# Graph attention layer: the query projection merged with keys and values, its rows scattered inside that stage

## The edit

Keys, values and queries are projected in one stage: 75 products in place of 50 and 25, and the query rows replace the normalised rows in `H2`. The ranks by target (class `Ranks`) are counted before the normalisation and finished behind it, with the one small matmul in the last PSUM bank of the projection. GpSimd scatters the 5 query tiles of a chunk as soon as the chunk is done, while the next chunk is projected. The buffer `targets` is cleared in the sort stage at the start of the program, by five stores of 128 x 1,280 floats. The store of `kept` is issued in the projection stage, on the same queue ahead of the stores of keys and values. The packed rows are read back at the head of `attend`, in five transfers that are issued ahead of the tables of the first batch; ScalarE copies the leading part by chunk, VectorE subtracts it, and TensorE waits for all five before its first product with `pick`. The function `pack` is gone.

```diff
+    K.targets = dram("targets", (NT * EP, D))
...
+                sp.wait_ge(blanked, 1)
+                for b in range(0, NT, CHUNK):
+                    sp.dma_start(K.targets.rearrange("(b r) n -> r b n", r=EP)[:, b:b + CHUNK, :], blank[:, :, :]).then_inc(stored, 16)
...
-                sp.wait_ge(stored, 16 * 11)
+                sp.wait_ge(stored, 16 * (11 + NT // CHUNK))
...
+                pool.memset(blank[:, :, :], 0.0).then_inc(blanked, 1)
...
+class Ranks:
+    def __init__(self, K, S, side):
+        self.K, self.side = K, side
+        self.has, self.incl, self.rank, self.far = (S.sb("r_" + x, [P, NT]) for x in ("has", "incl", "rank", "far"))
+        self.to = S.sb("r_to", [P, NT], i32)
+        self.counted, self.summed, self.ready = (S.sem("r_" + x) for x in ("c", "s", "rdy"))
+        self.scattered = S.indirect("r_sc")
+
+    def count(self, dve, link):
+        link(dve.tensor_single_scalar(self.has[:, :], self.K.count[self.side][:, :], 0.0, ALU.is_gt))
+        dve.tensor_tensor_scan(self.incl[:, :], self.has[:, :], self.has[:, :], 0.0, ALU.add, ALU.bypass).then_inc(self.counted, 1)
+
+    def add_up(self, pe, earlier):
+        pe.wait_ge(self.counted, 1)
+        pe.matmul(earlier, self.K.before[0:P, 0:P], self.incl[:, NT - 1:NT], start=True, stop=True).then_inc(self.summed, 1)
+
+    def finish(self, dve, link, earlier):
+        rank, far = self.rank, self.far
+        dve.wait_ge(self.summed, 1)
+        link(dve.tensor_copy(far[:, 0:1], earlier))
+        link(dve.tensor_scalar(rank[:, :], self.incl[:, :], far[:, 0:1], -1.0, ALU.add, ALU.add))
+        link(dve.tensor_scalar(far[:, :], self.has[:, :], -float(FAR), float(FAR), ALU.mult, ALU.add))
+        link(dve.tensor_tensor(rank[:, :], rank[:, :], far[:, :], ALU.max))
+        dve.tensor_copy(self.to[:, :], rank[:, :]).then_inc(self.ready, 1)
+
+    def scatter(self, pool, rows, t):
+        pool.indirect_dma_start(self.K.targets, bass.IndirectOffsetOnAxis(ap=self.to[:, t:t + 1], axis=0), rows[:, t, :], None,
+                                bounds_check=NT * EP - 1, oob_is_err=False).then_inc(self.scattered, 16)
+
+
-def project(K, name, src, weights, biases, tables, score=None, own=None, into=None, head_bias=None, bounds=None, norm=None):
+def project(K, name, src, weights, biases, tables, score=None, own=None, into=None, head_bias=None, bounds=None, norm=None, rank=None):
...
-    wide = [D] if into is not None else [table.shape[1] for table in tables]
+    tables = tables or [None] * M
+    wide = [D if table is None else table.shape[1] for table in tables]
+    leave = [m for m in range(M) if tables[m] is not None]
...
-        res = [] if into is not None else [[S.sb(f"res{i}{m}", [P, CHUNK, wide[m]]) for m in range(M)] for i in range(2)]
+        res = [{m: S.sb(f"res{i}{m}", [P, CHUNK, wide[m]]) for m in leave} for i in range(2)]
...
+        if rank is not None:
+            ranks, kept = Ranks(K, S, rank), S.sem("kp")
+            earlier = Y[BANKS - 1][:, 0:1]
+        per_chunk = 16 * len(leave)
         loads = 16 * (M + sum(b is not None for b in biases) + (score is not None) + (head_bias is not None))
...
+                if rank is not None:
+                    sp.wait_ge(normed.ready, CH)
+                    sp.dma_start(nodes(K.kept), K.H[:, :, :]).then_inc(kept, 16)
+                for c in range(CH if leave else 0):
                     tiles = slice(c * CHUNK, (c + 1) * CHUNK)
                     sp.wait_ge(ready, (c + 1) * CHUNK * M)
-                    for m in range(M):
+                    for m in leave:
                         sp.dma_start(nodes(tables[m])[:, tiles, :], res[c % 2][m][:, :, :]).then_inc(stored[c % 2], 16)
-                if into is None:
+                if rank is not None:
+                    sp.wait_ge(kept, 16)
+                if leave:
...
+                if rank is not None:
+                    pool.wait_ge(ranks.ready, 1)
+                    for c in range(CH):
+                        pool.wait_ge(ready, (c + 1) * CHUNK * M)
+                        for t in range(c * CHUNK, (c + 1) * CHUNK):
+                            ranks.scatter(pool, into, t)
+                    pool.wait_ge(ranks.scattered, 16 * NT)
...
+                if rank is not None:
+                    ranks.add_up(pe, earlier)
...
+                        if rank is not None and u == BANKS - 1:
+                            pe.wait_ge(ranks.ready, 1)
...
+                if rank is not None:
+                    rank_link = S.link(dve, "r_l")
+                    ranks.count(dve, rank_link)
                 if normed is not None:
                     normed.compute(dve, S.link(dve, "n_l"))
+                if rank is not None:
+                    ranks.finish(dve, rank_link, earlier)
                 dve.wait_ge(loaded, loads)
...
-                    to = into[:, t, :] if into is not None else res[c % 2][m][:, j, 0:D]
+                    to = res[c % 2][m][:, j, 0:D] if m in leave else into[:, t, :]
...
-def pack(K, name, side, src, packed):
...
-            @block.sync
-            def _(sp):
-                sp.dma_start(nodes(K.kept), K.H[:, :, :]).then_inc(kept, 16)
-                sp.wait_ge(zeroed, 1)
-                for b in range(0, NT, CHUNK):
-                    sp.dma_start(rows.rearrange("(b r) n -> r b n", r=EP)[:, b:b + CHUNK, :], zeros[:, :, :]).then_inc(cleared, 16)
-                sp.wait_ge(scattered, 16 * NT)
-                for b in range(0, NT, CHUNK):
-                    sp.dma_start(src[:, b:b + CHUNK, :], rows.rearrange("(b r) n -> r b n", r=EP)[:, b:b + CHUNK, :]).then_inc(in_, 16)
-                sp.wait_ge(kept, 16)
-
-            @block.gpsimd
-            def _(pool):
-                pool.wait_ge(cleared, 16 * NT // CHUNK)
-                pool.wait_ge(to_ready, 1)
-                for t in range(NT):
-                    pool.indirect_dma_start(rows, bass.IndirectOffsetOnAxis(ap=to[:, t:t + 1], axis=0), src[0:P, t, :], None,
-                                            bounds_check=NT * EP - 1, oob_is_err=False).then_inc(scattered, 16)
-
...
-                dve.wait_ge(in_, 16 * NT // CHUNK)
-                link(dve.tensor_copy(packed[0][:, 0:NT, :], src[:, :, :]))
-                link(dve.tensor_tensor(packed[1][:, 0:NT, :], src[:, :, :], packed[0][:, 0:NT, :].bitcast(fp32), ALU.subtract))
...
-def attend(K, name, a, packed, kv, side):
+def attend(K, name, a, kv, side):
...
+        packed = [S.sb(f"packed{x}", [EP, NT + 1, D], fp32r) for x in "lr"]
...
+        def block_rows(x, c):
+            return packed[x][:, c * CHUNK:(c + 1) * CHUNK, :].bitcast(fp32)
...
                 sp.dma_start(We[:, :], a["L1_gnn_We"]).then_inc(we_in, 16)
+                for c in range(NT // CHUNK):
+                    sp.dma_start(block_rows(1, c), K.targets.rearrange("(b r) n -> r b n", r=EP)[:, c * CHUNK:(c + 1) * CHUNK, :]).then_inc(rows_in[c], 16)
...
                     project_(0, h)
+                pe.wait_ge(split, NT // CHUNK + 2)
...
+                for c in range(NT // CHUNK):
+                    act.wait_ge(rows_in[c], 16)
+                    act.activation(packed[0][:, c * CHUNK:(c + 1) * CHUNK, :], block_rows(1, c), ACT.Copy).then_inc(led, 1)
...
+                for part in packed:
+                    dve.tensor_scalar(part[:, NT, :], over(K.ones[:, 0:1], [EP, D]), 0.0, None, ALU.mult).then_inc(split, 1)
                 dve.wait_ge(column_ready, 2)
                 picks(0)
+                for c in range(NT // CHUNK):
+                    dve.wait_ge(led, c + 1)
+                    dve.tensor_tensor(packed[1][:, c * CHUNK:(c + 1) * CHUNK, :], block_rows(1, c), block_rows(0, c), ALU.subtract).then_inc(split, 1)
...
-        packed = [S.sb(f"packed{x}", [EP, NT + 1, D], fp32r) for x in "lr"]
-        SN = Stage(K, "an_")
-        with SN.ctx:
-            H2 = SN.sb("H2", [EP, NT, D])
-            project(K, "a2_", H2[0:P], [a["L1_gnn_W" + c] for c in "kv"], [a["L1_gnn_b" + c] for c in "kv"], [kv[:, 0:D], kv[:, D:]],
-                    head_bias=a["L1_gnn_be"], norm=(K.X, H2[0:P], a["L1_gnn_ln1_g"], a["L1_gnn_ln1_b"], K.H, True))
-            Q = H2
-            project(K, "ap_", H2[0:P], [a["L1_gnn_Wq"]], [a["L1_gnn_bq"]], None, into=Q[0:P])
-            pack(K, "ar_", 1, Q, packed)
-        attend(K, "a3_", a, packed, kv, (0, 56, 120))
+        H2 = S.sb("H2", [P, NT, D])
+        project(K, "a2_", H2, [a["L1_gnn_W" + c] for c in "kvq"], [a["L1_gnn_b" + c] for c in "kvq"], [kv[:, 0:D], kv[:, D:], None],
+                head_bias=a["L1_gnn_be"], norm=(K.X, H2, a["L1_gnn_ln1_g"], a["L1_gnn_ln1_b"], K.H, True), into=H2, rank=1)
+    attend(K, "a3_", a, kv, (0, 56, 120))
```

More of the change, by code:

```diff
@@ L290, in sort_edges @@
         ends = S.sb("ends", [1, 2])
+        blank = S.sb("blank", [EP, CHUNK, D])
         keysP = {t: S.ps(f"keys{t}", [128, 2 * C]) for t in "TN"}
@@ L296, in sort_edges @@
```

(23 more changed lines are left out.)

## The computation

```python
xn = _layernorm(x, ln1_g, ln1_b)
q = (xn @ Wq + bq).reshape(n, H, DH)
k = (xn @ Wk + bk).reshape(n, H, DH)
v = (xn @ Wv + bv).reshape(n, H, DH)
ep = ef @ We + be
scores = jnp.einsum('ehd,ehd->eh', q[dst], k[src] + ep[:, None, :]) * scale * ew
attn = segment_softmax(scores, dst)
out = segment_sum(attn[:, :, None] * v[src], dst)
x = x + alpha * (out @ Wo + bo)
```

## Baseline

| What | us |
|---|---|
| median of 3 runs (lowest, highest) | 6318.16 (6308.97, 6327.38) |
| the profiled execution's own time, its span | 6310.46, 6308.7 |
| TensorE, VectorE, ScalarE, GpSimd busy | 4232.6, 3775.0, 1675.1, 3007.6 |
| VectorE's products of keys and values, first start to last start | 2750.72 to 2798.01 |
| VectorE's products of the queries | 2823.42 to 2847.34 |
| GpSimd's 25 scatters of query rows, 1.19 us each (median) | 2886.3 to 2922.4 |
| packed rows read back (5 transfers), first issued to last landed | 2926.25 to 2938.64 |
| VectorE's split of the rows, 3.49 us and 6.83 us | 2938.64 to 2948.99 |
| GpSimd's 49 builds of its half of `pick` in `attend` | 2961.8 to 3729.0 |

### One profiled run, no edit

One profiled execution on the slowest core, in us unless ns is written; L12 is line 12 of the kernel. 1 busy time (PEld: TensorE's weight loads), 2 busy tenths in 40 slices (PEclk: granted clock), 3 DMA queues, 4 the chain that ended last, 5 costly groups with the idle time before them and its releaser, 6 DMA issues. The chain is left out here.

```text
span 6308.7 us, 78796 instructions
## 1 busy us (share of the span) xinstructions
PE 4232.6 (67%) x24756; PEld 3682.5 (58%) x24756; DVE 3775.0 (60%) x8196; ACT 1675.1 (27%) x2189; POOL 3007.6 (48%) x2769
## 2 busy tenths in 40 slices
PE   0125787888546989952888862658749796289865
PEld 0114666666435888842766751655439696278864
DVE  7874888878514445442888873530178686743434
ACT  2312333333212222200222220111126464512211
POOL 0004777777554777204888753537437372320000
PEclk9757898999866999975889985778969897689977
DMA  9313555555402222114777761013212121001100
GB/s 108 4 31 117 176 181 176 179 175 179 137 15 68 63 61 56 27 50 140 238 231 238 245 204 39 14 38 97 78 48 78 57 76 41 14 5 66 60 13 23
DMA packets 544885, 606.13 MB, mean 96 GB/s; under 512 B 257025, under 2 KB 456877, under 8 KB 543214
## 3 DMA queue, kind: packets, MB, share of 16 engines
q1 hardware_dynamic: 400793, 340.34, 20.2%
q0 software_dynamic: 143808, 262.13, 14.1%
HBM read 409.18 MB, written 212.53 MB: 99 GB/s over the span
## 5 line engine op out<-in xcount | busy, mean ns | idle before, releaser
L637 POOL DMA_INDIRECT dense<-copies,cell x784 | 878.2, 1120 | 611.1 <-issue 329.3
L1386 POOL DMA_INDIRECT m_got<-mB,m_at x392 | 414.1, 1056 | 140.3 <-issue 140.3
L975 POOL DMA_INDIRECT t_trec<-natural,edge x392 | 399.3, 1019 | 153.7 <-issue 119.2
L1386 POOL DMA_INDIRECT m_got<-mA,m_at x392 | 402.1, 1026 | 134.3 <-issue 121.7
L1561 PE MATMUL m_prod<-m_W,m_xT 128*128 128x256 f32 x1568 | 392.6, 393 | 0.0
L1561 PEld LDWEIGHTS m_prod<-m_W,m_xT 128*128 128x128 f32 x1568 | 282.8, 190 | 78.4 <-issue 47.6
L1921 PE MATMUL t_hp<-t_T,t_w1l 128*128 128x320 f32 x1280 | 289.9, 314 | 28.4 <-DVE t_c2b L1854 25.3
L2337 POOL DMA_INDIRECT a_got<-aKV,idx x256 | 265.2, 1036 | 76.7 <-issue 76.7
L1838 DVE CAST t_hidl<-t_hid 128x640 fp32r<-128x640 f32 x160 | 84.6, 529 | 334.1 <-ACT t_hid L1969 331.4
L1515 ACT ACTIVATE m_act<-m_pre 128x1024 f32<-128x1024 f32 x98 | 103.6, 1057 | 679.6 <-DVE m_pre L1453 679.6
L1551 PE MATMUL m_tp<-ident,m_xn 128*128 128x128 f32 x784 | 129.9, 320 | 221.6 <-DVE m_xn L1493 221.0
(11 more groups left out here) (774 smaller groups left out, 14062.5 us busy)
## 6 DMA issues: line engine op xcount, KB each, us to landing
sums<-a_out SPq DMA_DIRECT2D x49, 1088.0 KB, 6.2
sums<-m_out SPq DMA_DIRECT2D x98, 512.0 KB, 3.7
dense<-m_blank SPq DMA_DIRECT2D x196, 195.3 KB
s_w<-in_L_ffn_w SPq DMA_DIRECT2D x16, 1024.0 KB
g1b_count<-dense SPq DMA_DIRECT2D x75, 183.1 KB
g2b_count<-dense SPq DMA_DIRECT2D x75, 183.1 KB
rec<-t_trec POOLq DMA_DIRECT2D x28, 476.0 KB
dense<-copies,cell POOLq DMA_INDIRECT x784
```

The lines of the kernel that those rows point to most:

```text
L637: pool.indirect_dma_start(K.dense[k], bass.IndirectOffsetOnAxis(ap=K.cell[k][:, t:t + 1], axis=0), K.copies[:, t:t + 1], None, bounds_chec ...
L975: pool.indirect_dma_start(self.got[slot][:, j, :], None, self.K.natural, bass.IndirectOffsetOnAxis(ap=self.K.edge[:, t:t + 1], axis=0)).th ...
L1386: pool.indirect_dma_start(got[slot][m][:, j, :], None, tables[m], bass.IndirectOffsetOnAxis(ap=at[slot][:, j, c:c + 1], axis=0)).then_inc( ...
```

## Timing with the edit

The kernel now needs 1.2% less time.

The kernel after took 6239.93 us (median; 6227.12 to 6247.94), the kernel before 6313.91 us in the same comparison. The ratio is 0.9878, 95% interval 0.9854 to 0.9902: 74 us faster by the medians, and between 62 and 92 by the interval. The profiled execution took 6227.12 us (span 6225.4), against 6310.46 us before.

A forecast was written before the change was run, and what follows sets the result against it. Between 2750 and 2965 us a chain of stages, not an engine, was taken to bound the kernel. Attend beginning 101 us earlier, less 13 lost at its head, with nothing for the clearing, gives -88 us: 6230 us, between 6205 and 6258.

The forecast's parts named there:

- Steps off a serial chain are worth their length: Between 2750 and 2965 us a chain of stages, not an engine, binds; shortening it starts attend 101 us earlier.
- The clearing costs the sort nothing: In the sort VectorE's chain is the limit and transfers are idle from 160 us on; nothing counted for the clearing.
- The store of the plain node rows (`kept`), first in the queue, holds up the third chunk by about 6 us: In the projection the kept store, estimated at 27 us, goes first and delays the third chunk by about 6 us.
- The last product ends near 2832 and attend starts near 2850: Projection's end: 25 more products add 21.6 us; the last scatters and stores need 17 to 18 us as before.
- Attend gives 13 us back: Attend's head: read-back ahead of the tables puts the first query product about 27 us after the start, not 14.1.
- the wait named, GpSimd's half of the pick: Attend's head: GpSimd's half of the pick waits for the tables, behind a read-back of 12.4 us alone.
- The slower case, a lower clock in attend: Attend's granted clock falls from 0.89 to about 0.6, TensorE limits, costing about 200 us: 6430 us; chance of slower 0.02.

## Review

### Why the prediction held: a serial chain shortened, less what slow stores and a later first product took back

The change made the kernel 74 us faster by the medians (ratio 0.9878, 0.9854 to 0.9902), because steps that ran one after another between the first key product and attend, 200.3 us of them, now overlap or stand elsewhere: that stretch is 109.1 us, and attend itself takes 12.2 us more. 91.2 less 12.2 is 79 us. 6230 us had been forecast, in a range of 6205 to 6258; 6239.93 came.

- **Steps off a serial chain are worth their length: right, and shown for two of them.** With only the clearing moved to the start of the program the stretch shrank by 31 us and the kernel took 6279.74 us, ratio 0.9954. With only the query projection merged in, the stretch shrank by 18.0 us and the kernel took 6298.47, ratio 0.998. The rest of the 91, some 42 us, was not isolated by a run, but the traces of these kernels add up to it. Gone from the stretch are 5.0 us from the store of the plain rows to the first scatter, the 36.0 us of 25 scatters, and the 28.6 us from the last scatter to attend (2922.4 to 2951.0), in which the rows were read back and split: 69.6 us. Against them the products take 86.6 us from first to last, where with the projection alone merged they took 66.1, and from the last product to the next stage pass 22.5 us, with the last five scatters in them, against 15.1. That leaves 41.7.
- **The clearing costs the sort nothing: right, though not for one of its reasons.** The sort's last compare starts at 390.4 us after and 390.0 before, though 3.3 MB more are written there. The forecast had put them where the transfers are idle, from 160 us on (4 GB/s in the kernel before, though 0.34 busy). They ran between 110 and 141 us, behind the copies of the edge attributes (the transfers' busy share was 1.04 up to 160 us), and VectorE's chain did not wait for them.
- **The store of the plain node rows (`kept`), first in the queue, holds up the third chunk by about 6 us: mis-sized, 21.6 us.** The step took kept (27 us) and one chunk of keys and values (10.6 us) for the whole load, which from the issue at 2748.65 would have let VectorE go on near 2786; it went on at 2797.37. Left out were the scatters, which now run beside the stores. That they stretch the stores is shown: with kept issued last VectorE still waited 10.7 us, and with the projection merged but no scatter in the stage it did not wait at all. As an estimate, kept (3.2 MB), the first chunk (1.28 MB) and the scatters of two chunks (1.28 MB) are 5.8 MB; at about 120 GB/s, the rate at which keys and values were stored before (118 in the window 2760 to 2798), that is 48 us, against 48.7 measured. So close a match is partly luck: with the clearing alone moved, kept and the scatters together moved 150 GB/s (2862 to 2898). With the wait of the fourth chunk VectorE waited 25.7 us, against 13.7 before.
- **That the stage is held by the stores' rate and not by their order was settled by two runs.** With kept issued last the stretch took 10.7 us longer, not less (6252.13 us in all). With the same stores cut by partitions into 112 and 13, no wait was left, the stretch fell by another 27.6 us to 81.5, and the kernel took 6210.01 us. The cause is the number of partitions of a store: with 125 outermost the transfers were 0.31 busy and moved 129 GB/s while kept went alone; cut, they were 0.76 busy and moved 247 over as long a window, and 0.98 busy in its 9 us from 2755 to 2764. The rows had the stores of 125 partitions at this rate all along, 10.6 us for a chunk; the forecast used it as a price and did not ask where it came from. The Trainium skill, DMA: Bandwidth & Descriptors, section "Why a DMA increments its semaphore by 16 and not by 1", says that such a transfer runs on the largest number of engines up to 16 that divides the outermost dimension of both its sides. By that rule 125 partitions get 5 of 16 engines, a share of 0.3125, and 112 get all; the shares of 0.31 and 0.98 in the traces agree.
- **The last product ends near 2832 and attend starts near 2850: 5 and 9 us too early.** Two errors partly cancelled. The wait was 15.6 us longer than forecast, but the 13.7 us of old store waits had been left in the sum. After the long wait TensorE's first products also came up to 1.7 us apart in place of 0.86; in the window of that wait the granted clock was 0.68 on the mean. The tail from the last product's start to attend was 22.5 us, not 17.6. It was 15.1 us with the projection merged and no scatters in the stage, and 15.4 with the scatters there and the stores cut, so it takes both, slow stores and scatters beside them.
- **Attend gives 13 us back, as the first query product comes at 27 us after its start in place of 14: right in size, 12.2 us, partly by luck.** The first query product came at 31.3 us, 17.2 later than before, and some 5 us of that were made good later in attend; where is not shown. The tables do come behind the packed rows, 21.9 us after the start. But the wait named, GpSimd's half of the pick, was not the one that ended last: it was done at 2884.5, while TensorE waited until 2889.74 for VectorE's split. The split, 7.9 us, stood behind VectorE's own pick and so behind the tables. When the split was put first, the product came at 28.6 us, held by edge attributes that land behind the packed rows; when the tables were issued first, it came at 31.6, held by ScalarE, which copies packed rows before attributes. Three engines' orders meet there, and neither swap removed the delay.
- **The slower case, a lower clock in attend: did not come.** Its middle ran at 0.89 in both kernels (3300 to 3500 before, 3208 to 3408 after). The windows of the kernel after, its first 149 us and two later stretches, put the loss at the head: TensorE is busy 107.89 us of the first 149, against 124.99 before, 17.1 us less and so about the delay of the first product, and like before from there on (167 to 170 of 200 us, against 169.22).

```profile
2859.00:3008.00 149.00, 107.89 (x588) 92.61 (x588) 106.74 (x136) 37.35 (x69) 109.47 (x91) 0.76 0.73 226
3008.00:3208.00 200.00, 169.62 (x934) 140.06 (x933) 176.43 (x221) 52.98 (x111) 164.09 (x135) 0.89 0.74 237
3208.00:3408.00 200.00, 166.61 (x918) 138.74 (x919) 176.27 (x220) 51.79 (x109) 163.66 (x136) 0.89 0.73 233
```

### What to carry to other kernels

When stages run strictly one after another, moving a step elsewhere gains its length, but add up all bytes that then run side by side, scatters of another queue included, at the rate that their shape reaches in the trace; moving a store within the queue did not help here. Such a sum is an estimate: uncut stores with scatters beside them moved 102 to 150 GB/s in these traces. A busy share of the transfers near 0.31 under a wait for a store says that the shape of the store is to be looked at: cutting 125 partitions into 112 and 13 gave 30 us more by the medians, 21 by the ratios, against 74 for the change itself. A read-back moved to the head of the next stage delays whatever is issued behind it, so follow the order of every engine there, not only the one that waits in the first row.

### What the runs showed of the hardware that was not expected

How evenly and how low a store of 125 partitions is held: the uncut stores of keys and values stood at 120 to 122 GB/s in most slices of 1.3 us. Cut, the kept store reached 387 GB/s and the stores of keys and values, with scatters beside them, up to 277 in slices of 2.25 us.

The same stages ahead of the change do not end at the same time in each execution. The first product of the layer started between 2750.1 and 2763.8 us in eight kernels, though only the sort differs ahead of it, and most of the spread comes in the message stage, whose last activation started between 1657.5 and 1674.9 us in the same eight. That is as much as most single steps studied here were worth, so they were judged by stretches inside the layer and not by the whole time.
